# Attention sums from fp32 values and an fp32 one-hot instead of three bf16 parts

## The chip, the cores and the metric

The kernel runs on one core of a Trainium2 chip. The metric is the device time of one execution in microseconds (us), as the median of several runs.

## What is computed

A graph network of 6250 nodes with 48 features and 200000 edges. First come a normalisation and a gated message sum, then four attention layers, then one graph convolution. The change touches only the attention layers. Cut to what matters, one layer is:

```python
Q, K = _ln(h @ Wq[i], gq[i], bq[i]), _ln(h @ Wk[i], gk[i], bk[i])
score = (Q[src] * K[dst]).sum(-1) + 0.1 * (edge_attr * Q[src][:, :RBF]).sum(-1) + logm[dst]
smax = jax.ops.segment_max(score, src, num_segments=N)
es = jnp.exp(jnp.minimum(score - smax[src], 20.0))
denom = jax.ops.segment_sum(es, src, num_segments=N)
alpha = es / (denom[src] + 1e-10)
aggi = jax.ops.segment_sum(alpha[:, None] * (h[dst] @ Wm[i]), src, num_segments=N)
```

All of it is fp32. The sum over the edges of a node (`segment_sum` of `es * h[dst]` and of `es`) is the step that changes.

## The kernel before, in words

The edges are sorted by source node and packed into 456 groups of 512 edges (128 partitions by J = 4 columns); each group belongs to one block of 125 nodes. The attention loop works on pairs of groups: 228 pairs a layer, 912 in four layers. So a tile of a pair has GJ = 8 columns of edges on 128 partitions. Names: `oh2` is the bf16 one-hot of a pair (128 edges by 8 by 128 nodes), `ohT2` its transpose, `own` the query rows of the block, `row2` the gathered rows of the edges' far ends (`tab` and `rec` in the profile), `es` the exponentials, `fvals` the weighted values (8 by 49, `work` in the profile), `agg_bank` two PSUM banks (`p_agg`, `p_t`), `acc` the running sums.

The loop is a software pipeline written out by hand. Each engine has its own list of a step's work, run in order; engines meet only at semaphores. `run_pairs` runs the first 6 steps unrolled, then 36 turns of a hardware loop of 6 steps, and the last 6 steps unrolled. In step i:

- VectorE (lines 1810 to 1842), in this order: `products(i)` L1724, `higher(i-1)` L1735, `weigh(i-2)` L1784, `highest(i-1)` L1740, `scores(i)` L1730, `under(i-2)` L1790, `group_max(i-1)` L1745, `sums(i-3)` L1806 twice with `run_max` L1750 between, five operations on two columns (`high` to `low`, L1755 to L1775), `lowest(i-2)` L1795, `shifted(i-1)` L1780.
- ScalarE (lines 1951 to 1964): `highs(i-2)` L1944, four of the eight `mask(i)` L1932, `middles(i-2)` L1949, the other four `mask(i)`, `negative(i+1)` L1922, `exps(i-1)` L1937. `mask` writes, per column of edges, the score or -1e30 where the edge is not of the node. `higher(i)` needs all eight masks of pair i.
- TensorE (lines 2047 to 2056): `flip_tops(i-1)` L2023 (two fp32 transposes), `queries(i+1)` L2013, `gather_max(i-1)` L2032, `sums(i-2)` L2043.
- SyncE loads one-hots and query rows six pairs deep, GpSimd gathers `row2` by indirect DMA, also six deep.

The sums are exact in bf16 parts: `highs`, `under`, `middles`, `lowest` split the fp32 values into three bf16 tiles `v3`, and TensorE multiplies the bf16 one-hot with each: 8 by 3 matmuls of 128x128 by 128x49. An earlier stage of the kernel (L1448) already does such a sum with an fp32 one-hot and fp32 values, and its ScalarE copy of the one-hot to fp32 is L1404.

Of the kernel before, what the change touches and what calls it, by code (L numbers as in the profile page):

```python
# [7 lines left out]
BF16 = mybir.dt.bfloat16  # L8
ALU = mybir.AluOpType
ACT = mybir.ActivationFunctionType  # L10
# [7 lines left out]
J = 4  # L18
EG = P * J
# [6 lines left out]
G = 2  # L26
R = 6
KR = 4
CLIP = 485165195.4097903
PAIRS = NG // G  # L30
GJ = G * J
# [10 lines left out]
PARTS = 3  # L42
MW = PARTS * H + 2
VW = H + 1
# [63 lines left out]
def run_pairs(eng, body):  # L108

    rounds = (PAIRS - 1) // R  # L110
    for i in range(R):
        body(Pair(0, i), i)
    with eng.Fori(1, rounds) as t:
        for u in range(R):
            body(Pair(t, u), u)
    for i in range(rounds * R, PAIRS):
        body(Pair(0, i), i % R)
# [19 lines left out]
def at_least(i, k):  # L137

    return fixed(i) is None or fixed(i) >= k
# [12 lines left out]
def build(nc, x, src, dst, ea, weight, z, mult, Wq, gq, bq, Wk, gk, bk, Wm, Wu, go, bo,  # L152
          F1W, F1b, F2W, F2b, gn, bn, emb, adapt, W1, b1, out):
    ctx = ExitStack()
    with ctx:
# [6 lines left out]
        def sem(name):  # L162
            return ctx.enter_context(nc.semaphore(name))

        def dram(name, shape, dt=F32):
# [99 lines left out]
        rec_f = [rec_t[:, s * J * RG:(s + 1) * J * RG] for s in range(U)]  # L265
        rec_w = [t.rearrange("p (j c) -> p j c", j=J) for t in rec_f]
        ea_x = [rec_t[:, s * J * RBF:(s + 1) * J * RBF] for s in range(U)]
        v3 = [rec_t[:, s * 588:(s + 1) * 588].bitcast(BF16)
              .rearrange("p (k j c) -> p k j c", k=PARTS, j=GJ) for s in range(2)]
        row_f = [tab_t[:, s * J * KW:(s + 1) * J * KW] for s in range(U)]  # L270
        row = [t.rearrange("p (j c) -> p j c", j=J) for t in row_f]
        pair_f = ([tab_t[:, s * GJ * KW:(s + 1) * GJ * KW] for s in range(U // G)]
# [73 lines left out]
        agg_bank = [p_agg, p_t[1]]  # L346
# [4 lines left out]
        def bc(ap, shape):  # L351
            return ap.to_broadcast(shape)
# [1140 lines left out]
        l_arg = sem("l_arg")  # L1493
        l_es = sem("l_es")
        l_vals = sem("l_vals")
        l_vhi = sem("l_vhi")
        l_rest = sem("l_rest")
        l_vmid = sem("l_vmid")
        l_v3 = sem("l_v3")
        l_agg = sem("l_agg")  # L1500
        l_acc = sem("l_acc")
        w_end = sem("w_end")
# [67 lines left out]
        far3 = [three(flat_b, KW, HB), three(hots_t[:, :].bitcast(F32), KW, HB)]  # L1570
        own3 = [three(tab_t[:, :], QW, HB), three(rec_t[:, :], QW, HB)]
        fvals = [t.rearrange("p (j c) -> p j c", j=GJ) for t in vals]
        frest = [t.rearrange("p (j c) -> p j c", j=GJ) for t in rest]

        with nc.Block() as block:
            @block.sync
# [99 lines left out]
            def _(v):  # L1676
# [6 lines left out]
                with v.Fori(0, LAYERS) as l:  # L1683
# [97 lines left out]

                    def weigh(i, u):
                        v.wait_ge(l_es, i + base + 1)
                        v.scalar_tensor_tensor(out=fvals[u % 2], in0=bc(es[u][:, 0:GJ].unsqueeze(2), [P, GJ, VW]), scalar=CLIP,  # L1784
                                               in1=row2[u][:, :, H + 1:KW], op0=ALU.min, op1=ALU.mult).then_inc(l_vals, 1)

                    def under(i, u):
                        s = u % 2
                        v.wait_ge(l_vhi, i + base + 1)
                        v.tensor_tensor(frest[s], fvals[s], v3[s][:, 0], ALU.subtract).then_inc(l_rest, 1)  # L1790

                    def lowest(i, u):
                        s = u % 2
                        v.wait_ge(l_vmid, i + base + 1)
                        v.tensor_tensor(v3[s][:, 2], frest[s], v3[s][:, 1], ALU.subtract).then_inc(l_v3, 1)  # L1795

                    def sums(i, u, g):
                        if g == 0:
                            v.wait_ge(l_agg, i + base + 1)
                            if at_least(i, R):  # L1800
                                v.wait_ge(kept[u], SUMMED + before_pair(16, l, i))
                                v.sem_inc(held, 1)
                        else:
                            v.wait_ge(l_acc, G * (i + base) + g)
                        a = u * G + g
                        v.scalar_tensor_tensor(out=acc[a], in0=acc[(a - 1) % (G * R)],  # L1806
                                               scalar=es[u][:, GJ + g:GJ + g + 1], in1=agg_bank[u % 2][:, g * VW:(g + 1) * VW],
                                               op0=ALU.mult, op1=ALU.add).then_inc(l_acc, 1)

                    def step(i, u, now, one, two, three_):  # L1810
                        a, b, c = (u - 1) % R, (u - 2) % R, (u - 3) % R
                        if now:
                            products(i, u)
                        if one:
                            higher(i - 1, a)
                        if two:
                            weigh(i - 2, b)
                        if one:
                            highest(i - 1, a)
                        if now:  # L1820
                            scores(i, u)
                        if two:
                            under(i - 2, b)
                        if one:
                            group_max(i - 1, a)
                        if three_:
                            sums(i - 3, c, 0)
                        if one:
                            run_max(i - 1, a)
                        if three_:  # L1830
                            sums(i - 3, c, 1)
                        if one:
                            high(i - 1, a)
                            fall(i - 1, a)
                            under_high(i - 1, a)
                            middle(i - 1, a)
                            fallen(i - 1, a)
                            low(i - 1, a)
                        if two:
                            lowest(i - 2, b)  # L1840
                        if one:
                            shifted(i - 1, a)
                    run_pairs(v, lambda i, u: step(i, u, True, at_least(i, 1), at_least(i, 2), at_least(i, 3)))
# [32 lines left out]
            def _(act):  # L1876
                with act.Fori(0, LAYERS) as l:
# [57 lines left out]
                    def exps(i, u):  # L1935
                        act.wait_ge(l_arg, i + base + 1)
                        act.activation(es[u][:, :], arg[u][:, :], ACT.Exp).then_inc(l_es, 1)  # L1937

                    def highs(i, u):
                        s = u % 2  # L1940
                        act.wait_ge(l_vals, i + base + 1)
                        if at_least(i, 2):
                            act.wait_ge(l_agg, i + base - 1)
                        act.activation(v3[s][:, 0], fvals[s], ACT.Copy).then_inc(l_vhi, 1)  # L1944

                    def middles(i, u):
                        s = u % 2
                        act.wait_ge(l_rest, i + base + 1)
                        act.activation(v3[s][:, 1], frest[s], ACT.Copy).then_inc(l_vmid, 1)  # L1949

                    def step(i, u, now, one, two):
                        a, b = (u - 1) % R, (u - 2) % R
                        if two:
                            highs(i - 2, b)
                        if now:
                            mask(i, u, range(0, J))
                        if two:
                            middles(i - 2, b)
                        if now:
                            mask(i, u, range(J, GJ))  # L1960
                            if before(i + 1, PAIRS):
                                negative(i + 1, (u + 1) % R)
                        if one:
                            exps(i - 1, a)
                    negative(Pair(0, 0), 0)
                    run_pairs(act, lambda i, u: step(i, u, True, at_least(i, 1), at_least(i, 2)))
                    step(Pair(0, PAIRS), PAIRS % R, False, True, True)
                    step(Pair(0, PAIRS + 1), (PAIRS + 1) % R, False, False, True)
                    act.wait_ge(a_kept, l + 1)
                    act.sem_inc(held, 1)  # L1970
                    sums_of_blocks(act, 0, NB // 2, NB, a_sums)
# [6 lines left out]
            def _(pe):  # L1978
                with pe.Fori(0, LAYERS) as l:
# [55 lines left out]

                    def sums(i, u):
                        s = u % 2
                        pe.wait_ge(l_v3, i + base + 1)
                        if at_least(i, 2):
                            pe.wait_ge(l_acc, G * (i + base - 1))  # L2040
                        for j in range(GJ):
                            for k in range(PARTS):
                                mm = pe.matmul(agg_bank[s][:, j // J * VW:(j // J + 1) * VW], oh2[u][:, j, :], v3[s][:, k, j, :],  # L2043
                                               start=(j % J == 0 and k == 0), stop=(j % J == J - 1 and k == PARTS - 1))
                        mm.then_inc(l_agg, 1)

                    def step(i, u, now, one, two):
                        a, b = (u - 1) % R, (u - 2) % R
                        if one:
                            flip_tops(i - 1, a)  # L2050
                        if now and before(i + 1, PAIRS):
                            queries(i + 1, (u + 1) % R)
                        if one:
                            gather_max(i - 1, a)
                        if two:
                            sums(i - 2, b)
# [260 lines left out]
```

## Time and profile before

| | |
|---|---|
| median of 3 runs | 17343.56 us (17339.04 to 17360.29) |
| profiled execution | 17358.85 us, span 17357.1 us |
| PE / VectorE / ScalarE / GpSimd busy | 9736.7 / 9994.3 / 6749.0 / 5196.5 us |
| pairs in the attention loop, all layers | 912 |

How to read it: the busy times are sums over the whole program, whose stages have different limits. The attention loops of the four layers are some 1340 us each. So a change in them is to be read from one step of the loop, not from the totals. PE is TensorE, DVE VectorE, ACT ScalarE, POOL GpSimd, SP SyncE. PEclk is the granted TensorE clock as a share of 2.4 GHz.

### The profile page before, as it was taken

The numbers are of one execution on the slowest core, as the hardware profiler recorded it, in microseconds if no ns is written. First come the engines' busy times: TensorE is split into PE (matmuls) and PEld (weight loads), VectorE is DVE, ScalarE is ACT, GpSimd is POOL, SyncE is SP. The second block draws the span as 40 slices with busy tenths as digits, with TensorE's granted clock in tenths as the row PEclk, the third lists the DMA queues.
The fourth block names the chain that finished last, engine by engine and source line by source line (L and its number), as shares of the span: only waits on it lengthen the run. The fifth ranks groups of instructions, "written<-read, shape, count | busy, mean of one in ns | idle before, by whom it ended". The sixth has DMA issues, their size and how long they took to land. (4 is left out here: it accounts for less than half of the span.)

```text
span 17357.1 us, 511264 instructions
## 1 busy us (share of the span) xinstructions
PE 9736.7 (56%) x128847; PEld 8113.9 (47%) x128847; DVE 9994.3 (58%) x37024; ACT 6749.0 (39%) x18565; POOL 5196.5 (30%) x7101
## 2 busy tenths in 40 slices
PE   1488886667774555554555545555545555533332
PEld 1255555567774445553445544445544455531222
DVE  6766666667774138873158871168851188832344
ACT  0133333333331137761147741157731177722110
POOL 3377776533330013320023310023310033300154
PEclk7555555555555555555555555555555555555555
DMA  6344448986666876656876647776647766646534
GB/s 212 74 118 118 118 118 252 300 225 189 189 188 159 239 221 178 178 141 180 243 207 178 179 107 228 233 196 178 178 114 232 233 184 178 178 91 158 138 87 79
DMA packets 3657983, 3035.59 MB, mean 175 GB/s; under 512 B 1439811, under 2 KB 3442991, under 8 KB 3657507
## 3 DMA queue, kind: packets, MB, share of 16 engines
q1 hardware_dynamic: 2449069, 1415.81, 33.2%
q10 hardware_dynamic: 966544, 947.48, 16.9%
q0 software_dynamic: 242144, 669.65, 14.0%
q8 instruction: 98, 1.61, 0.0%
q14 instruction: 128, 1.05, 0.0%
HBM read 2047.98 MB, written 971.84 MB: 174 GB/s over the span
## 5 line engine op out<-in xcount | busy, mean ns | idle before, releaser
L1932 ACT ACTIVATE meta<-meta,score 128x128 f32<-128x128 bf16 x7296 | 2315.4, 388 | 249.6 <-DVE score L1730 249.6
L1666 POOL CAST idx<-unit_of 128x2 int32 (+1 forms) x912 | 170.0, 186 | 7009.3 <-SPq L1622 4663.1
L1062 POOL DMA_INDIRECT rec_d<-rec,idx x1564 | 1550.1, 991 | 716.1 <-issue 481.6
L1102 PE MATMUL p_t<-own,hots 125*128 125x98 bf16 x10944 | 1032.9, 279 | 1137.0 <-DMA rec<-xea_d 958.1
L1102 PEld LDWEIGHTS p_t<-own,hots 125*128 125x128 bf16 x10944 | 865.1, 138 | 1303.9 <-issue 1302.8
L2023 PE MATMUL p_mT<-ident,meta 128*128 128x128 f32 x1824 | 623.2, 445 | 1382.1 <-DVE meta L1740 1382.1
L1670 POOL DMA_INDIRECT tab<-xrow_d,idx x1216 | 1160.0, 954 | 701.1 <-POOL idx L1666 494.8
L1711 DVE SCALAR_TENSOR_TENSOR tab<-rec,p_t 128x160 f32<-128x160 f32 x912 | 293.8, 322 | 1784.2 <-PE p_t L1102 1784.2
L1102 PE MATMUL p_agg<-own,hots 125*128 125x98 bf16 (+1 forms) x8208 | 734.3, 273 | 611.1 <-DMA rec<-xea_d 318.6
L1448 PE MATMUL p_agg<-work,meta 128*128 128x49 f32 x3648 | 873.0, 414 | 354.7 <-DVE acc L1368 346.3
L1902 ACT ACTIVATE tab<-p_t 128x232 f32<-128x232 f32 x912 | 332.7, 365 | 1827.7 <-DVE tab L1711 1822.0
L1102 PE MATMUL p_mg<-own,hots 125*128 125x98 bf16 (+1 forms) x8208 | 735.0, 273 | 505.3 <-DMA rec<-xea_d 283.1
L1448 PEld LDWEIGHTS p_agg<-work,meta 128*128 128x128 f32 x3648 | 812.1, 328 | 391.2 <-issue 390.4
L2023 PEld LDWEIGHTS p_mT<-ident,meta 128*128 128x128 f32 x1824 | 263.1, 203 | 1499.4 <-issue 1478.1
L1102 PEld LDWEIGHTS p_agg<-own,hots 125*128 125x128 bf16 x8208 | 615.5, 137 | 741.2 <-issue 739.7
L1102 PEld LDWEIGHTS p_mg<-own,hots 125*128 125x128 bf16 x8208 | 616.7, 137 | 631.4 <-issue 628.9
L1090 DVE TENSOR_SCALAR hots<-row_iota,rec 128x128 bf16<-128x128 bf16 x3648 | 693.4, 263 | 373.4 <-DMA own<-ei_d 296.8
L1944 ACT ACTIVATE rec<-work 128x392 bf16<-128x392 f32 x912 | 483.4, 530 | 1074.6 <-DVE work L1784 1074.6
L2032 PE MATMUL p_mg<-parts,hots 125*128 125x1 bf16 x14592 | 486.4, 166 | 515.7 <-DVE parts L1775 514.0
L851 DVE SCALAR_TENSOR_TENSOR hots<-row_out,tab,below 128x128 bf16<-128x128 f32 (+3 forms) x1564 | 768.1, 547 | 0.0
L2032 PEld LDWEIGHTS p_mg<-parts,hots 125*128 125x128 bf16 x14592 | 436.6, 105 | 596.6 <-DVE parts L1775 594.6
L1670 POOL DMA_INDIRECT rec<-xrow_d,idx x608 | 580.0, 954 | 348.7 <-POOL idx L1666 247.3
(355 smaller groups left out, 26609.5 us busy)
## 6 DMA issues: line engine op xcount, KB each, us to landing
xrow_d<-tab ACTq DMA_DIRECT2D x1824, 196.0 KB
hots<-xohT_d ACTq DMA_DIRECT2D x1824, 128.0 KB
hots<-yohT_d SPq DMA_DIRECT2D x608, 256.0 KB
hots<-yoh_d SPq DMA_DIRECT2D x608, 256.0 KB
rec<-xea_d SPq DMA_DIRECT2D x1824, 80.0 KB
own<-far_d SPq DMA_DIRECT2D x1824, 73.5 KB
row_out<-keyT_d SPq DMA_DIRECT2D x391, 256.0 KB
rec<-rec_d SPq DMA_DIRECT2D x456, 182.0 KB
```

What stands on the lines that cost most here:

```text
L851: ins = v.scalar_tensor_tensor(out=equal(s, j)[0:w, :, 0:w], in0=keyT[u % KR][0:w, 0:j + 1, 0:w], scalar=keys[0:w, ds(i * J + j, 1)], in1= ...
L1062: pool.indirect_dma_start(out=rec_d[:, :], out_offset=bass.IndirectOffsetOnAxis(ap=idx[u][0:w, j:j + 1], axis=0), in_=rec_w[u][0:w, j, :], ...
L1090: ins = v.tensor_scalar(place[:, j, :], row_iota[:, :], tile[:, j, col:col + 1], None, ALU.is_equal)
L1102: mm = pe.matmul(bank[:, j * width:(j + 1) * width], hotT[0:NP, j * P:(j + 1) * P], table[0:NP, k * width:(k + 1) * width], start=(k == 0) ...
L1448: mm = pe.matmul(p_agg[:, 0:VW], ohf[u % S][:, j, :], gvals[u % 2][:, j, :], start=(j == 0), stop=(j == J - 1))
L1670: pool.indirect_dma_start(out=pair_f[u][:, g * J * KW:(g + 1) * J * KW], out_offset=None, in_=xrow_d[:, :], in_offset=bass.IndirectOffsetO ...
L1711: v.scalar_tensor_tensor(out=row[u][:, :, 0:RBF], in0=ea_x[u].rearrange("p (j c) -> p j c", j=J), scalar=0.1, in1=far_bank[u % 4][:, 0:J * ...
L1902: act.activation(row[u][:, :, RBF:KW], far_bank[u % 4][:, 0:J * KW].rearrange("p (j c) -> p j c", j=J)[:, :, RBF:KW], ACT.Copy).then_inc(x ...
L1932: act.activation(masked[s][:, j, :], neg[s][:, j, :], ACT.Identity, bias=score[u][:, j:j + 1]).then_inc(l_mask, 1)
L1944: act.activation(v3[s][:, 0], fvals[s], ACT.Copy).then_inc(l_vhi, 1)
L2023: mm = pe.transpose(p_mT[s][:, g * P:(g + 1) * P], tops[s][:, g, :], ident[:, :])
L2032: mm = pe.matmul(p_mg[:, j:j + 1], ohT2[u][0:NP, j * P:(j + 1) * P], parts[u % 2][:, j // J, k:k + 1], start=(k == 0), stop=(k == PARTS - 1))
```

## The change

The values are no longer split. ScalarE copies the bf16 one-hot of a pair to fp32 (`whole`, 1024 elements per partition, into the space of `big_a`, idle in this loop), and TensorE makes 8 fp32 matmuls of it with `fvals`. `under` and `lowest` on VectorE and `highs` and `middles` on ScalarE are gone. ScalarE's list of a step is new: masks 0 to 3, `exps(i-1)`, masks 4 to 7, `negative(i+1)`, `whole(i-1)`. `weigh` gets a wait for the matmuls that read the same `fvals` buffer two pairs before, and `sums` on VectorE one for its own earlier sums.

```diff
                     def weigh(i, u):
                         v.wait_ge(l_es, i + base + 1)
+                        if at_least(i, 2):
+                            v.wait_ge(l_agg, i + base - 1)
+                        v.sem_inc(held, 1)
...
-                    def under(i, u):
...
-                    def lowest(i, u):
...
                     def sums(i, u, g):
                         if g == 0:
                             v.wait_ge(l_agg, i + base + 1)
+                            if at_least(i, 1):
+                                v.wait_ge(l_acc, G * (i + base))
...
-                    def highs(i, u):
...
-                    def middles(i, u):
...
+                    def whole(i, u):
                         if at_least(i, 2):
                             act.wait_ge(l_agg, i + base - 1)
+                        act.sem_inc(held, 1)
+                        act.activation(whole_oh[u % 2], oh2[u], ACT.Copy).then_inc(l_whole, 1)
+
+                    def step(i, u, now, one):
+                        a = (u - 1) % R
                         if now:
                             mask(i, u, range(0, J))
+                        if one:
+                            exps(i - 1, a)
                         if now:
                             mask(i, u, range(J, GJ))
                             if before(i + 1, PAIRS):
                                 negative(i + 1, (u + 1) % R)
                         if one:
-                            exps(i - 1, a)
+                            whole(i - 1, a)
...
                     def sums(i, u):
                         s = u % 2
-                        pe.wait_ge(l_v3, i + base + 1)
+                        pe.wait_ge(l_vals, i + base + 1)
+                        pe.wait_ge(l_whole, i + base + 1)
                         if at_least(i, 2):
                             pe.wait_ge(l_acc, G * (i + base - 1))
                         for j in range(GJ):
-                            for k in range(PARTS):
-                                mm = pe.matmul(agg_bank[s][:, j // J * VW:(j // J + 1) * VW], oh2[u][:, j, :], v3[s][:, k, j, :],
-                                               start=(j % J == 0 and k == 0), stop=(j % J == J - 1 and k == PARTS - 1))
+                            mm = pe.matmul(agg_bank[s][:, j // J * VW:(j // J + 1) * VW], whole_oh[s][:, j, :], fvals[s][:, j, :],
+                                           start=(j % J == 0), stop=(j % J == J - 1))
```

ScalarE's instructions in a step of the hardware loop, before the change, from `exps` of one step to `negative` of the next (`meta` holds masks and negatives, `rec<-work` the bf16 parts):

```order
L1937 ACTIVATE es<-arg 128x10 [waits l_arg]
L1944 ACTIVATE rec<-work 128x392 [waits l_agg,l_vals]
L1927 REGISTER_ALU
L1932 ACTIVATE meta<-meta,score 128x128 [waits l_top,l_neg,l_score]
L1932 ACTIVATE meta<-meta,score 128x128 x3
L1949 ACTIVATE rec<-work 128x392 [waits l_rest]
L1932 ACTIVATE meta<-meta,score 128x128 x4
```

The same engine and place after the change (lines have moved: `mask` is L1919, `exps` L1924, `negative` L1909, `whole` L1930, which writes `big_a`):

```order
L1914 REGISTER_ALU
L1919 ACTIVATE meta<-meta,score 128x128 [waits l_top,l_neg,l_score]
L1919 ACTIVATE meta<-meta,score 128x128 x3
L1924 ACTIVATE es<-arg 128x10 [waits l_arg]
L1919 ACTIVATE meta<-meta,score 128x128 x4
L1907 ISA [waits key_in2]
L1909 ACTIVATE meta<-hots 128x1024 [waits l_mask]
L1930 ACTIVATE big_a<-hots 128x1024 [waits l_agg]
```

`exps`, which stood behind `negative` at the end of a step, now stands between the two halves of the masks, and it waits for `l_arg`, which `shifted` gives.

VectorE in a step after the change, from `products` to `group_max` (`higher` is L1731, `weigh` L1783, `highest` L1736, `scores` L1726, `group_max` L1741):

```order
L1720 TENSOR_TENSOR meta<-tab,p_x 128x392 [waits l_own]
L1729 REGISTER_ALU
L1731 TENSOR_TENSOR meta<-meta 128x2x256 [waits l_mask]
L1781 REGISTER_ALU [waits l_es]
L1783 SCALAR_TENSOR_TENSOR work<-es,rec 128x392 [waits l_agg]
L1736 TENSOR_TENSOR meta<-meta 128x256 [waits l_two]
L1726 TENSOR_REDUCE score<-meta 128x8 [waits l_prod]
L1741 TENSOR_REDUCE gmax<-p_mT 125x2 [waits l_mT]
```

`under` stood between the last two of these; nothing has taken its place.

## Rows read from the trace of the kernel before

**Rows 1.** Busy us by engine in two stretches, clock, DMA; last is the attention loop.
```profile
core 0: us, PE busy (x) PEld busy (x) DVE busy (x) ACT busy (x) POOL busy (x), PEclk, DMA share, GB/s
1000.00:2000.00 1000.00, 818.91 (x5384) 518.51 (x5382) 682.66 (x2887) 361.08 (x1347) 763.47 (x770) 0.50 0.47 118
6500.00:7600.00 1100.00, 652.62 (x13776) 586.64 (x13773) 955.82 (x3353) 827.30 (x2235) 389.27 (x559) 0.50 0.66 178
```

**Rows 2.** VectorE's waits in the first layer's loop: total us, times, longest.
```profile
DVE arg L1780 <- PE p_mg L2032: 96.0, 227, 0.9
DVE meta L1724 <- issue: 22.8, 37, 0.6
```

**Rows 3.** VectorE in time order, one step: start, length, line, idle before.
```profile
7001.26 0.16 DVE L1780 TENSOR_TENSOR arg<-score,p_mg 128x8 f32<-128x8 f32 x1 [0.42 <-PE p_mg L2032]
7001.56 0.56 DVE L1724 TENSOR_TENSOR meta<-tab,p_x 128x392 f32<-128x392 f32 x1
7002.04 0.68 DVE L1735 TENSOR_TENSOR meta<-meta 128x512 f32<-128x512 f32 x1
...
7003.12 0.42 DVE L1740 TENSOR_TENSOR meta<-meta 128x256 f32<-128x256 f32 x1
7003.45 0.55 DVE L1730 TENSOR_REDUCE score<-meta 128x8 f32<-128x392 f32 x1
7003.92 0.56 DVE L1790 TENSOR_TENSOR work<-work,rec 128x392 f32<-128x392 f32 x1
7004.40 0.42 DVE L1745 TENSOR_REDUCE gmax<-p_mT 125x2 f32<-125x256 f32 x1
...
7006.00 0.16 DVE L1775 TENSOR_TENSOR parts<-below_hi,parts 125x2 bf16<-125x2 f32 x1
7006.08 0.56 DVE L1795 TENSOR_TENSOR rec<-work,rec 128x392 bf16<-128x392 f32 x1
7007.06 0.16 DVE L1780 TENSOR_TENSOR arg<-score,p_mg 128x8 f32<-128x8 f32 x1 [0.42 <-PE p_mg L2032]
```

**Rows 4.** ScalarE in time order, the same step.
```profile
7001.02 1.04 ACT L1922 ACTIVATE meta<-hots 128x1024 bf16<-128x1024 bf16 x1
7001.97 0.20 ACT L1937 ACTIVATE es<-arg 128x10 f32<-128x10 f32 x1
...
7004.04 1.28 ACT L1932 ACTIVATE meta<-meta,score 128x128 f32<-128x128 bf16 x4 [0.28 <-DVE score L1730]
...
7005.64 1.26 ACT L1932 ACTIVATE meta<-meta,score 128x128 f32<-128x128 bf16 x4
```

**Rows 5.** TensorE in time order, the same step.
```profile
7001.09 1.16 PE L2043 MATMUL p_agg<-rec,hots 128*128 128x49 bf16 x24
7003.68 0.69 PE L2023 MATMUL p_mT<-ident,meta 128*128 128x128 f32 x2 [1.43 <-DVE meta L1740]
...
7006.22 0.80 PE L2032 MATMUL p_mg<-parts,hots 125*128 125x1 bf16 x24 [0.85 <-DVE parts L1775]
```

**Rows 6.** VectorE in the layer's second step, which has no L1790 and no L1795.
```profile
6389.67 0.42 DVE L1740 TENSOR_TENSOR meta<-meta 128x256 f32<-128x256 f32 x1
...
6390.88 0.42 DVE L1745 TENSOR_REDUCE gmax<-p_mT 125x2 f32<-125x256 f32 x1 [0.31 <-PE p_mT L2023]
...
6392.22 0.15 DVE L1775 TENSOR_TENSOR parts<-below_hi,parts 125x2 bf16<-125x2 f32 x1
6393.26 0.16 DVE L1780 TENSOR_TENSOR arg<-score,p_mg 128x8 f32<-128x8 f32 x1 [0.89 <-PE p_mg L2032]
```

**Rows 7.** ScalarE's exponential of the same layer's start.
```profile
6395.31 0.21 ACT L1937 ACTIVATE es<-arg 128x10 f32<-128x10 f32 x1
```

**Rows 8.** VectorE's next operation, which waited for it.
```profile
6395.55 0.57 DVE L1784 SCALAR_TENSOR_TENSOR work<-es,tab 128x392 f32<-128x392 f32 x1 [0.92 <-ACT es L1937]
```

**Rows 9.** The earlier stage's fp32 sums, TensorE in time order.
```profile
4702.42 1.92 PE L1448 MATMUL p_agg<-work,meta 128*128 128x49 f32 x8 [0.86 <-DVE acc L1368]
```

**Rows 10.** By line, whole program: that stage's one-hot copy, ns min/median/max.
```profile
L1404 ACT ACTIVATE meta<-hots x456: 629/630/632, 3689.9 to 5281.1; 128x512 f32<-128x512 bf16 x152
```

**Rows 11.** Page, costliest groups: count | busy us, mean ns | idle before.
```profile
L1944 ACT ACTIVATE rec<-work 128x392 bf16<-128x392 f32 x912 | 483.4, 530 | 1074.6 <-DVE work L1784 1074.6
```

More of the change, by code:

```diff
@@ L267, in build @@
         ea_x = [rec_t[:, s * J * RBF:(s + 1) * J * RBF] for s in range(U)]
-        v3 = [rec_t[:, s * 588:(s + 1) * 588].bitcast(BF16)
-              .rearrange("p (k j c) -> p k j c", k=PARTS, j=GJ) for s in range(2)]
+        whole_oh = [big_a_t[:, :, :].rearrange("p a b -> p (a b)")[:, s * G * EG:(s + 1) * G * EG].rearrange("p (j n) -> p j n", j=GJ)
+                    for s in range(2)]
         row_f = [tab_t[:, s * J * KW:(s + 1) * J * KW] for s in range(U)]
@@ L1495, in build @@
         l_vals = sem("l_vals")
[L1496 to L1499, printed above, removed]
+        l_whole = sem("l_whole")
         l_agg = sem("l_agg")
@@ L1572, in build @@
         fvals = [t.rearrange("p (j c) -> p j c", j=GJ) for t in vals]
-        frest = [t.rearrange("p (j c) -> p j c", j=GJ) for t in rest]
         with nc.Block() as block:
@@ L1783, in weigh @@
                         v.wait_ge(l_es, i + base + 1)
+                        if at_least(i, 2):
+                            v.wait_ge(l_agg, i + base - 1)
+                        v.sem_inc(held, 1)
                         v.scalar_tensor_tensor(out=fvals[u % 2], in0=bc(es[u][:, 0:GJ].unsqueeze(2), [P, GJ, VW]), scalar=CLIP,
                                                in1=row2[u][:, :, H + 1:KW], op0=ALU.min, op1=ALU.mult).then_inc(l_vals, 1)
-                    def under(i, u):
-                        s = u % 2
-                        v.wait_ge(l_vhi, i + base + 1)
-                        v.tensor_tensor(frest[s], fvals[s], v3[s][:, 0], ALU.subtract).then_inc(l_rest, 1)
-                    def lowest(i, u):
-                        s = u % 2
-                        v.wait_ge(l_vmid, i + base + 1)
-                        v.tensor_tensor(v3[s][:, 2], frest[s], v3[s][:, 1], ALU.subtract).then_inc(l_v3, 1)
                     def sums(i, u, g):
@@ L1821, in step @@
                             scores(i, u)
-                        if two:
-                            under(i - 2, b)
                         if one:
@@ L1838, in step @@
                             low(i - 1, a)
-                        if two:
-                            lowest(i - 2, b)
                         if one:
@@ L1937, in exps @@
                         act.activation(es[u][:, :], arg[u][:, :], ACT.Exp).then_inc(l_es, 1)
-                    def highs(i, u):
-                        s = u % 2
-                        act.wait_ge(l_vals, i + base + 1)
+                    def whole(i, u):
                         if at_least(i, 2):
                             act.wait_ge(l_agg, i + base - 1)
-                        act.activation(v3[s][:, 0], fvals[s], ACT.Copy).then_inc(l_vhi, 1)
-                    def middles(i, u):
[L1947 to L1954, printed above, removed]
+                        act.sem_inc(held, 1)
+                        act.activation(whole_oh[u % 2], oh2[u], ACT.Copy).then_inc(l_whole, 1)
+                    def step(i, u, now, one):
+                        a = (u - 1) % R
                         if now:
                             mask(i, u, range(0, J))
-                        if two:
-                            middles(i - 2, b)
+                        if one:
+                            exps(i - 1, a)
                         if now:
@@ L1963, in step @@
                         if one:
-                            exps(i - 1, a)
+                            whole(i - 1, a)
                     negative(Pair(0, 0), 0)
-                    run_pairs(act, lambda i, u: step(i, u, True, at_least(i, 1), at_least(i, 2)))
-                    step(Pair(0, PAIRS), PAIRS % R, False, True, True)
-                    step(Pair(0, PAIRS + 1), (PAIRS + 1) % R, False, False, True)
+                    run_pairs(act, lambda i, u: step(i, u, True, at_least(i, 1)))
+                    step(Pair(0, PAIRS), PAIRS % R, False, True)
                     act.wait_ge(a_kept, l + 1)
```

## Prediction

> **What bounds the kernel now.** I read first the busy times by stretch [rows 1]. In the attention loop VectorE is busy 955.82 of 1100 us, 87%, more than any other engine, so it looks like the bound. But the waits say something else too: once a step, 227 times a layer, VectorE stands still before L1780 for TensorE's `gather_max` [rows 2]. So the next view is one step in time order, on three engines. A step is the distance of two L1780, 7007.06 - 7001.26 = 5.80 us [rows 3]. It is a ring: `shifted` (L1780), `higher` (L1735), `highest` (L1740), TensorE's flip (L2023), `group_max` (L1745), the small operations down to `low` (L1775), TensorE's `gather_max` (L2032), `shifted` again. The reader should see two places where VectorE's work only fills time in which TensorE is awaited anyway:
>
> - From `highest` to `group_max` pass 4.40 - 3.12 = 1.28 us [rows 3]. TensorE's flip begins at 3.68 and is through at 4.37 [rows 5]; `group_max` begins at 4.40. `scores` and `under` lie inside.
> - From `low` to `shifted` pass 1.06 us [rows 3]. TensorE begins at 6.22 and is through at 7.02 [rows 5]; `shifted` begins at 7.06. `lowest` lies inside.
>
> The trace holds the proof in small: in a layer's second step neither `under` nor `lowest` exists. There the first distance is 6390.88 - 6389.67 = 1.21 us and the second 6393.26 - 6392.22 = 1.04 us, and the missing work shows as idle, 0.31 and 0.89 us [rows 6].
>
> **What is removed.** On VectorE `under` and `lowest`, 0.56 us each [rows 3], 912 times. By the rows just read they give back 1.28 - 1.21 = 0.07 us at the most and 0.02 at the most. In the loop the flip's end stands 0.03 us ahead of `group_max`, about the gap that any such wait leaves (0.04 us behind `gather_max`), so I take nothing for both, and keep 0.07 us for the range. On ScalarE `highs` (530 ns) goes [rows 11] and `middles` with it; ScalarE idles 1074.6 us before `highs` alone [rows 11], so this is worth nothing by itself.
>
> **What is added.** (a) ScalarE's `whole`, 1024 columns. `negative`, as large, takes 1.04 us [rows 4]; the earlier stage's copy of 512 columns to fp32 takes 0.63 us [rows 10], twice that is 1.26. (b) 8 fp32 matmuls in place of 24 bf16 ones: the earlier stage's 8 of the same shape take 1.92 us [rows 9], the 24 take 1.16 [rows 5], so 0.76 us more. (c) Waits of `weigh` and of VectorE's `sums` for matmuls that ended a step or more ago: nothing. Whether (a) and (b) matter depends on the slack in the new step, worked out below.
>
> **What is moved, and costs.** `exps(i-1)` waits for `shifted(i-1)`, the last thing in VectorE's step i. Until now it was last in ScalarE's list; now four masks of pair i stand behind it. The first thing but one in VectorE's next step, `higher(i)`, needs these masks. So a new piece enters the ring: shifted, exps, four masks, higher. Let S be the start of `shifted`:
>
> - `shifted` takes 0.16 us [rows 3]; ScalarE begins 0.04 behind what it waits for (L1730 ends 7004.00, the mask starts 7004.04) [rows 3, 4]. `exps` starts at S + 0.20.
> - `exps` lasts 0.20 us, and a ScalarE operation begins about 0.09 before the one ahead of it is over (7001.02 + 1.04 against 7001.97) [rows 4]. The masks start at S + 0.31.
> - Four masks last 1.26 us [rows 4]: S + 1.57.
> - VectorE follows ScalarE by 0.03 us (6395.31 + 0.21 against 6395.55) [rows 7, 8]. `higher` starts at S + 1.60.
>
> Before, `higher` started at S + 0.78 [rows 3]. That is 0.82 us more a step. Everything from `higher` to the next S is 5.02 us [rows 3] and stays, as shown above. A step becomes 6.62 us.
>
> **Is there slack for the rest?** In the new step `negative` may be dispatched 0.09 before the masks end, at S + 1.48, and takes 0.95 up to the next dispatch [rows 4]; `whole` as long or up to 1.26: it ends at S + 3.4 to 3.7. `scores` starts 1.41 behind `higher` [rows 3] and ends at S + 3.56, so the first four masks start at S + 3.6 or a little later and end by S + 5.0; the next `exps` comes at S + 6.82. `whole` could take 2.5 us before it cost anything. On TensorE the sums start at S - 0.17 [rows 3, 5] and end at S + 1.75; the next flip is wanted 1.64 us behind `higher` [rows 3, 5], at S + 3.24. There are 1.5 us to spare. VectorE's `sums` wants them at about S + 4.3. DMA is at 0.66 of its time with loads six pairs deep [rows 1], and a longer step asks less of it.
>
> **One thing is given back.** At each turn of the hardware loop VectorE loses time before `products` (L1724): 22.8 us in 37 places, 0.62 each, where an ordinary step has 0.14 (7001.42 to 7001.56) [rows 2, 3]. These 0.48 us lie between `shifted` and `higher`, where VectorE now waits 0.82 anyway. So they vanish.
>
> **The sum.** A turn of six steps: 6 x 0.82 - 0.48 = 4.44 us; 36 turns: 159.8. The other 11 of a layer's 227 steps with such masks: 11 x 0.82 = 9.0. A layer 168.8, four layers +675 us. The profiled execution took 17358.85 us, 15 more than the median; on the median of 17343.56 the sum gives 18019 us, 3.9% slower.
>
> **Unknown costs.** Whether an Exp and a mask overlap by 0.09 like other neighbours [rows 4] is not seen: if not, +0.09 x 908 = +82. ScalarE might wake 0.14 late, as TensorE does behind L1740 (3.54 to 3.68) [rows 3, 5], in place of 0.04: +91. In favour: 0.07 at the flip, -64, and 0.02 at `shifted`, -18. Together 17937 to 18192; both bad ends at once are unlikely, so the forecast's own range is 17930 to 18130.
>
> **Rivals.**
>
> *VectorE's lighter load shortens the step.* 1.12 us of 5.80 leave the busiest engine; their slots (0.48 from L1790 to L1745, and 0.56) would give 912 x 1.04 = -948, 16395 us. For it speaks the 87% [rows 1]. Against it: the second step of a layer, where both are missing and neither distance shrinks by more than 0.07 [rows 6], and the masks, which end 0.82 too late. It decides only if the masks behind `exps` end by S + 0.75. The Trainium skill (Perfetto Trace Analysis, Identifying the Most-Contended Engine) has the engine of highest occupancy optimised first; by that rule the result is this rival's. The trace agrees on which engine it is, not that the step follows its load.
>
> *The clock rises.* With fp32 sums TensorE is busier. If the granted clock went from 0.50 (1.2 GHz) to 2.4 GHz in the loop, flip and gather would be halved: `group_max` could follow `highest` by VectorE's own 0.80 us (`highest` to `under` [rows 3]), -0.48, and 0.80 us of L2032 shrink by 0.40. 675 - 908 x 0.88 = -124: 17220 us, faster. Against it: from 1000 to 2000 us PE is busy 82% of the time and the clock stays 0.50 [rows 1]; the new loop has some 4.3 us in 6.6, 64% (now 652.62 of 1100 us, 59%, or 3.5 us a step, and 0.76 more). The Trainium skill (TensorE: Matmul & The Clock Gate, What's actually happening) says that activity releases a throttle on this clock; this stretch does not bear that out for such a load.
>
> *The fp32 sums become late.* Were they unpipelined or slowed beyond 3.4 us (S - 0.17 to S + 3.24), the flip would wait. At 4.0 us: +0.6 x 908, 18560 us. Rows 9 give 1.92. The same size would come of a `whole` well over 2.5 us.
>
> *Gain and loss cancel.* If `under`'s 0.48 us came off after all, the step would grow by 0.34: 675 - 436, 17583 us, still slower. For no change at all, 0.74 us a step would have to be found, more than `under` has; there is little room for it.
>
> **How the numbers follow.** Forecast 0.80; the late sums or copy 0.07; partial gain 0.04; VectorE's load 0.05; the clock 0.02; no change 0.02. A measurement of this kernel can tell about 0.2%. Faster by more than that: 0.07; within it: 0.02; slower: 0.91. The range is the forecast's, widened to 17900 to 18150, since only the ends next to it are likely.
>
> **What would show it.** Right: a wait of some 0.8 us before `higher` (L1731) for ScalarE's masks in every step; `gmax` idle 0.4 us for the flip, `arg` idle 0.9 us for L2010; steps of 6.6 us and none longer at the turns; L1930 near 1.04 to 1.26 us; sums 1.9 us; VectorE busy about 61% in the loop (87% of 5.9 us less 1.12, over 6.6); other stages unchanged; clock 0.50. Wrong: masks that end before VectorE wants them, a flip that waits for the sums, or a granted clock above 0.50.

## The result, and the profile after

The changed kernel takes 18055.95 us (18053.22 to 18067.99, 4 runs) against 17345.96 us (4 runs): ratio 1.041, 95% interval 1.0392 to 1.0428. That is 710 us more, where 675 were forecast (18019, range 17900 to 18150). The profiled execution's span is 18056.0 us, 698.9 more than before. Of all the runs in this document one, the fourth of the first experiment, fell into a slower state (19171.59 us, mean granted clock 0.389 for 0.508); the ratios leave it out.

The page of the kernel after, line by engine and three groups (count | busy us, mean ns | idle before and who ended it):

```profile
PE 11813.7 (65%) x121551; PEld 10310.6 (57%) x121551; DVE 9282.5 (51%) x35200; ACT 6839.7 (38%) x17653; POOL 5216.0 (29%) x7101
...
L2021 PE MATMUL p_agg<-work,big_a 128*128 128x49 f32 x7296 | 1654.4, 414 | 0.0
...
L1731 DVE TENSOR_TENSOR meta<-meta 128x512 f32<-128x512 f32 x912 | 631.5, 692 | 616.6 <-ACT meta L1919 616.5
...
L1924 ACT ACTIVATE es<-arg 128x10 f32<-128x10 f32 x912 | 193.2, 212 | 1787.6 <-DVE arg L1776 1787.6
```

VectorE has 712 us less to do and the kernel is 710 us longer. `higher` (L1731), which never waited, now waits 616.6 us for the masks, and `exps` (L1924) waits 1787.6 us for `shifted`. The same two stretches as in [rows 1], by windows:

```profile
1000.00:2000.00 1000.00, 819.80 (x5391) 518.69 (x5390) 682.14 (x2883) 360.95 (x1346) 765.58 (x770) 0.50 0.44 118
6500.00:7600.00 1100.00, 952.63 (x10866) 916.00 (x10865) 716.29 (x2633) 750.44 (x1815) 344.73 (x494) 0.50 0.57 157
```

The early stretch is as it was. In the attention loop VectorE fell from 87% to 65% busy (61% were forecast), and TensorE rose from 59% to 87%, not to the 64% of the prediction. VectorE's waits in that window (total us, times, longest), which answer to [rows 2]:

```profile
DVE arg L1776 <- PE p_mg L2010: 147.5, 165, 0.9
DVE meta L1731 <- ACT meta L1919: 110.0, 165, 0.8
DVE gmax L1741 <- PE p_mT L2001: 65.6, 165, 0.4
DVE meta L1720 <- issue: 17.6, 28, 0.6
```

Two of the four waits stand where the removed operations were: the wait before `arg` grew from 0.42 to 0.89 us, and 0.40 appeared before `gmax`. One step on VectorE, in time order, answers to [rows 3]:

```profile
7000.87 0.16 DVE L1776 TENSOR_TENSOR arg<-score,p_mg 128x8 f32<-128x8 f32 x1 [0.89 <-PE p_mg L2010]
7001.16 0.56 DVE L1720 TENSOR_TENSOR meta<-tab,p_x 128x392 f32<-128x392 f32 x1
7002.48 0.69 DVE L1731 TENSOR_TENSOR meta<-meta 128x512 f32<-128x512 f32 x1 [0.75 <-ACT meta L1919]
...
7003.56 0.42 DVE L1736 TENSOR_TENSOR meta<-meta 128x256 f32<-128x256 f32 x1
...
7004.85 0.43 DVE L1741 TENSOR_REDUCE gmax<-p_mT 125x2 f32<-125x256 f32 x1 [0.40 <-PE p_mT L2001]
...
7007.51 0.16 DVE L1776 TENSOR_TENSOR arg<-score,p_mg 128x8 f32<-128x8 f32 x1 [0.90 <-PE p_mg L2010]
```

From `shifted` to `higher` pass 1.61 us (forecast 1.60, before 0.78), from `highest` to `group_max` 1.29 (before 1.28), and a step is 6.64 us (forecast 6.62). ScalarE's step beside it:

```profile
7001.07 0.21 ACT L1924 ACTIVATE es<-arg 128x10 f32<-128x10 f32 x1 [1.94 <-DVE arg L1776]
7001.18 1.26 ACT L1919 ACTIVATE meta<-meta,score 128x128 f32<-128x128 bf16 x4
7002.35 1.04 ACT L1909 ACTIVATE meta<-hots 128x1024 bf16<-128x1024 bf16 x1
7003.30 1.04 ACT L1930 ACTIVATE big_a<-hots 128x1024 f32<-128x1024 bf16 x1
```

`exps` starts 0.20 behind `shifted`, the masks 0.11 later, and they end at 7002.44, 0.04 ahead of `higher`. The copy costs what `negative` costs. TensorE's step answers to [rows 5]:

```profile
7000.69 3.63 PE L2021 MATMUL p_agg<-work,big_a 128*128 128x49 f32 x16
7004.13 0.68 PE L2001 MATMUL p_mT<-ident,meta 128*128 128x128 f32 x2
```

Here something else came than was forecast. The 8 fp32 matmuls of a pair stand in the trace as 16 records and fill 3.44 us up to the flip, without a gap. The prediction gave them 1.92 and TensorE 1.5 us to spare. In fact nothing is left: `highest` is over at 7003.98, the flip starts 0.15 later, as it did before by 0.14, and just then TensorE is free. So from this trace alone two causes can stand behind the 6.64 us: the order on ScalarE, and the fp32 sums. The experiments take them apart.

At a turn of the hardware loop, VectorE:

```profile
7020.79 0.16 DVE L1776 TENSOR_TENSOR arg<-score,p_mg 128x8 f32<-128x8 f32 x1 [0.89 <-PE p_mg L2010]
7021.58 0.56 DVE L1720 TENSOR_TENSOR meta<-tab,p_own 128x392 f32<-128x392 f32 x1 [0.63 <-issue]
7022.40 0.69 DVE L1731 TENSOR_TENSOR meta<-meta 128x512 f32<-128x512 f32 x1 [0.25 <-ACT meta L1919]
...
7024.77 0.42 DVE L1741 TENSOR_REDUCE gmax<-p_mT 125x2 f32<-125x256 f32 x1 [0.40 <-PE p_mT L2001]
7025.33 0.27 DVE L1797 SCALAR_TENSOR_TENSOR acc<-acc,es,p_t 128x49 f32<-128x49 f32 x1
...
7027.66 0.16 DVE L1776 TENSOR_TENSOR arg<-score,p_mg 128x8 f32<-128x8 f32 x1 [0.90 <-PE p_mg L2010]
```

`products` comes 0.50 late, and `higher` starts 1.61 behind `shifted` all the same: this part of the turn's cost hides in the wait for the masks. The step still takes 6.87 us, 0.23 more than the others. The rest lies behind `group_max` (L1741): the next operation, `sums` (L1797), starts 0.56 us behind it here and 0.34 in an ordinary step (7004.85 to 7005.19).

### The profile page after: what moved, and what is told of

Read it like the earlier page. It is cut to its first block and busy times, and to the rows that moved or that the text cites. A ratio compares the mean times of both kernels' runs of the same rounds, so it can differ in the third digit from the quotient of the medians.

```text
span 18056.0 us, 497552 instructions
## 1 busy us (share of the span) xinstructions
PE 11813.7 (65%) x121551; PEld 10310.6 (57%) x121551; DVE 9282.5 (51%) x35200; ACT 6839.7 (38%) x17653; POOL 5216.0 (29%) x7101
## 3 DMA queue, kind: packets, MB, share of 16 engines
q14 instruction: 127, 1.04, 0.0%
## 5 line engine op out<-in xcount | busy, mean ns | idle before, releaser
L1919 ACT ACTIVATE meta<-meta,score 128x128 f32<-128x128 bf16 x7296 | 2314.8, 388 | 156.9 <-DVE score L1726 72.7
L2021 PE MATMUL p_agg<-work,big_a 128*128 128x49 f32 x7296 | 1654.4, 414 | 0.0
L2021 PE MATMUL p_t<-work,big_a 128*128 128x49 f32 x7296 | 1654.3, 414 | 0.0
L2021 PEld LDWEIGHTS p_t<-work,big_a 128*128 128x128 f32 x7296 | 1591.5, 330 | 0.0
L2021 PEld LDWEIGHTS p_agg<-work,big_a 128*128 128x128 f32 x7296 | 1591.3, 330 | 0.0
L1448 PE MATMUL p_agg<-work,meta 128*128 128x49 f32 x3648 | 872.9, 414 | 355.0 <-DVE acc L1368 346.1
L1448 PEld LDWEIGHTS p_agg<-work,meta 128*128 128x128 f32 x3648 | 812.0, 327 | 391.5 <-issue 390.1
L1731 DVE TENSOR_TENSOR meta<-meta 128x512 f32<-128x512 f32 x912 | 631.5, 692 | 616.6 <-ACT meta L1919 616.5
L1924 ACT ACTIVATE es<-arg 128x10 f32<-128x10 f32 x912 | 193.2, 212 | 1787.6 <-DVE arg L1776 1787.6
```

The costliest lines, as they stand in the source:

```text
L1448: mm = pe.matmul(p_agg[:, 0:VW], ohf[u % S][:, j, :], gvals[u % 2][:, j, :], start=(j == 0), stop=(j == J - 1))
L1731: v.tensor_tensor(four[:, :, 0:2, :], four[:, :, 0:2, :], four[:, :, 2:4, :], ALU.max).then_inc(l_two, 1)
L1919: act.activation(masked[s][:, j, :], neg[s][:, j, :], ACT.Identity, bias=score[u][:, j:j + 1]).then_inc(l_mask, 1)
```

## The experiments

All ratios are to the kernel before on the same chip, with the 95% interval. In the first four experiments the kernel before took 17378.08 us, 0.2% more than the 17343.56 from which their expected times were reckoned, and in the last three 17354.71 us. So an expected time is to be compared through the ratio: those of the third and fourth are met by the ratio, though the times lie 12 and 35 us above what was expected.

### The order alone

```diff
                         if two:
                             middles(i - 2, b)
+                        if one:
+                            exps(i - 1, a)
                         if now:
                             mask(i, u, range(J, GJ))
                             if before(i + 1, PAIRS):
                                 negative(i + 1, (u + 1) % R)
-                        if one:
-                            exps(i - 1, a)
```

> The kernel before with one edit: exps stands between the two halves of the masks, as in the change; the three bf16 parts stay. Theory A (the order is a cause that suffices by itself): higher starts 1.60 us behind shifted in place of 0.78, a step is 6.6 us, the time 18020 us (17950 to 18100). Theory C (the fp32 sums on TensorE are the only cause): the step stays 5.8 us and the time within 17300 to 17380 us.

Measured: 18070.92 us, ratio 1.0394 (1.0373 to 1.0415). VectorE in time order:

```profile
7000.53 0.16 DVE L1780 TENSOR_TENSOR arg<-score,p_mg 128x8 f32<-128x8 f32 x1 [0.42 <-PE p_mg L2032]
...
7002.14 0.69 DVE L1735 TENSOR_TENSOR meta<-meta 128x512 f32<-128x512 f32 x1 [0.75 <-ACT meta L1932]
...
7007.18 0.16 DVE L1780 TENSOR_TENSOR arg<-score,p_mg 128x8 f32<-128x8 f32 x1 [0.42 <-PE p_mg L2032]
```

With bf16 sums of 1.16 us and all of VectorE's work in place, moving one 0.2 us operation ahead of four others costs the whole loss: 1.61 us from `shifted` to `higher`, 6.65 us a step. Theory C, that only the fp32 sums cost time, falls.

### The fp32 sums alone

```diff
-                        if one:
-                            exps(i - 1, a)
                         if now:
                             mask(i, u, range(J, GJ))
                             if before(i + 1, PAIRS):
                                 negative(i + 1, (u + 1) % R)
                         if one:
+                            exps(i - 1, a)
                             whole(i - 1, a)
```

> The changed kernel with one edit: exps stands behind negative again, ahead of whole; the fp32 sums stay. Theory A as the prediction had it (sums of 1.9 us, TensorE with 1.5 us to spare): the loss is gone, 17280 to 17345 us. Theory B (both causes, side by side: the trace after shows 16 matmul records of 3.43 us in all between gather and flip, so TensorE is free only at shifted + 3.25 us while the flip would be wanted at shifted + 2.42): higher no longer waits for masks, but the flip waits 0.83 us for the sums, a step is again 6.6 us and the time 18030 us (17980 to 18080). Theory C expects the same as B.

Measured: 18076.75 us, ratio 1.04 (1.0382 to 1.0417). VectorE, then TensorE, in time order:

```profile
7003.15 0.16 DVE L1776 TENSOR_TENSOR arg<-score,p_mg 128x8 f32<-128x8 f32 x1 [0.89 <-PE p_mg L2009]
...
7003.93 0.68 DVE L1731 TENSOR_TENSOR meta<-meta 128x512 f32<-128x512 f32 x1
...
7005.00 0.42 DVE L1736 TENSOR_TENSOR meta<-meta 128x256 f32<-128x256 f32 x1
...
7007.09 0.42 DVE L1741 TENSOR_REDUCE gmax<-p_mT 125x2 f32<-125x256 f32 x1 [1.20 <-PE p_mT L2000]
```

```profile
7002.98 3.63 PE L2020 MATMUL p_agg<-work,big_a 128*128 128x49 f32 x16
7006.40 0.65 PE L2000 MATMUL p_mT<-ident,meta 128*128 128x128 f32 x2
```

`higher` is back at 0.78 behind `shifted`, but `highest`, over at 7005.42, waits for its flip until TensorE has worked off the sums at 7006.40; `group_max` idles 1.20 us. The prediction's theory (A, with 1.5 us to spare on TensorE) falls too; theory B holds. The flip starts 0.98 behind the end of `highest` in place of 0.14, that is 0.84 us late, about as much as the order costs (0.83); and since the two causes lie side by side in a step, the change pays only once.

### bf16 sums, the change's order kept

`weigh` writes its values rounded once to bf16, and TensorE makes 8 bf16 matmuls with them, so the middle and low parts are left out.

```diff
-        fvals = [t.rearrange("p (j c) -> p j c", j=GJ) for t in vals]
+        fvals = [t.bitcast(BF16)[:, 0:GJ * VW].rearrange("p (j c) -> p j c", j=GJ) for t in vals]
...
-                            mm = pe.matmul(agg_bank[s][:, j // J * VW:(j // J + 1) * VW], whole_oh[s][:, j, :], fvals[s][:, j, :],
+                            mm = pe.matmul(agg_bank[s][:, j // J * VW:(j // J + 1) * VW], oh2[u][:, j, :], fvals[s][:, j, :],
```

> The changed kernel, order kept, but weigh writes its values rounded once to bf16 and TensorE makes 8 bf16 matmuls with the bf16 one-hot (the middle and low parts are left out; whole still runs and is waited for, but not read). Sums take about 0.4 us. Theories A and B: the order holds the step at 6.6 us, 18020 us (17950 to 18060). Theory C: 5.8 us, 17250 to 17350 us.

Measured: 18071.99 us, ratio 1.0399 (1.0381 to 1.0416). TensorE, and VectorE's wait:

```profile
7002.97 0.68 PE L2001 MATMUL p_mT<-ident,meta 128*128 128x128 f32 x2 [2.94 <-DVE meta L1736]
...
7006.39 0.49 PE L2021 MATMUL p_agg<-work,big_b 128*128 128x49 bf16 x8
```

```profile
DVE meta L1731 <- ACT meta L1919: 110.5, 165, 0.8
```

The sums fell from 3.44 us to 0.49 and the time did not move.

### Both undone

Both edits above at once; the middle and low parts are left out here too.

> Both edits at once: the changed kernel with values rounded once to bf16 and 8 bf16 matmuls (middle and low parts left out), and exps behind negative. Neither the order nor the sums hold the step; what is left of the change is that under and lowest are gone from VectorE. Theories A and B: they lay in TensorE's shadow, so 5.7 to 5.8 us a step and 17270 to 17345 us. Theory D (VectorE's load sets the step, 1.04 us of slots less): 16400 to 16950 us.

Measured: 17379.93 us against 17378.08, ratio 1.0 (0.9991 to 1.001). VectorE:

```profile
7001.69 0.16 DVE L1776 TENSOR_TENSOR arg<-score,p_mg 128x8 f32<-128x8 f32 x1 [0.90 <-PE p_mg L2009]
...
7004.83 0.42 DVE L1741 TENSOR_REDUCE gmax<-p_mT 125x2 f32<-125x256 f32 x1 [0.40 <-PE p_mT L2000]
...
7007.50 0.16 DVE L1776 TENSOR_TENSOR arg<-score,p_mg 128x8 f32<-128x8 f32 x1 [0.90 <-PE p_mg L2009]
```

What is left of the change is that VectorE has two operations a step less (`under` and `lowest`), and that ScalarE's parts have given way to the copy; TensorE's sums are shorter too, 0.49 us for 1.16. All this gives back nothing: 5.81 us a step, the work replaced by idle of 0.40 and 0.48 us more. This settles that the two lay in TensorE's shadow.

### The fp32 sums placed where TensorE idles

From here on no work is taken away; it is placed otherwise. 6 matmuls stay ahead of the flip, 2 go behind `queries`; VectorE's `sums` comes one step later, and `exps` is last.

```diff
+LATE = 2
...
-                            sums(i - 3, c, 0)
+                            sums(i - 4, c, 0)
...
                         if now and before(i + 1, PAIRS):
                             queries(i + 1, (u + 1) % R)
+                        if three_:
+                            late_sums(i - 3, (u - 3) % R)
                         if one:
                             gather_max(i - 1, a)
```

> The changed kernel with exps behind negative, and the fp32 sums of a pair split on TensorE: 6 of the 8 matmuls behind the gather (2.6 us), the last 2 (0.86 us) a step later between queries and gather, where TensorE idled 0.86 us; VectorE adds the sums one step later. Nothing else is changed and no work is saved. Theory B (what holds the second experiment's step is only that 3.43 us stand ahead of the flip): TensorE is free for the flip at shifted + 2.39 and it is wanted at + 2.42, so the step is 5.8 us again and the ratio to before 0.995 to 1.003. If fp32 sums cost by something else (their total on TensorE, or contention), it stays at 1.03 to 1.04.

Measured: 17399.74 us against 17354.71, ratio 1.0025 (1.0016 to 1.0035). TensorE:

```profile
7005.83 2.77 PE L2025 MATMUL p_t<-work,big_a 128*128 128x49 f32 x12
7008.43 0.69 PE L2002 MATMUL p_mT<-ident,meta 128*128 128x128 f32 x2
7008.90 1.21 PE L1992 MATMUL p_x<-own,hots 125*128 125x49 bf16 x24
7009.94 1.07 PE L2025 MATMUL p_t<-work,big_a 128*128 128x49 f32 x4
7010.97 0.80 PE L2011 MATMUL p_mg<-parts,hots 125*128 125x1 bf16 x24
```

The flip at 7008.43 follows the 6 matmuls without a wait. The same fp32 sums cost 0.25% instead of 4%. It was not their total but that 3.44 us stood ahead of the flip.

### The same, with products in VectorE's wait

`LATE = 3`, and on VectorE `products(i + 1)` between `low` and `shifted`:

```diff
-                        if now:
-                            products(i, u)
                         if one:
                             higher(i - 1, a)
...
+                        if now and before(i + 1, PAIRS):
+                            products(i + 1, (u + 1) % R)
                         if one:
                             shifted(i - 1, a)
```

> The same with 5 matmuls ahead of the flip and 3 behind queries, and products of the next pair put between low and shifted on VectorE, into the 0.9 us in which it waits for the gather. Theory: the VectorE path from shifted to higher falls from 0.78 to about 0.3 us, the flip could come at + 1.94, TensorE is free at + 1.97 and then runs almost without a gap (5.57 us of issue a step): step 5.6 us, ratio 0.98 to 0.992. If VectorE's wait cannot be used so, the ratio stays at 1.00 or above.

Measured: 17137.33 us, ratio 0.9873 (0.9856 to 0.9889). By windows, the attention loop:

```profile
6500.00:7600.00 1100.00, 1097.23 (x12840) 1078.69 (x12840) 838.88 (x3118) 887.47 (x2143) 408.02 (x585) 0.50 0.69 186
```

There are 195 steps in the window, 5.64 us each. TensorE is busy 1097 of 1100 us and waits for no other engine in them, while VectorE still waits for it before `group_max` (94.4 us) and `shifted` (67.4 us). So TensorE is the bound now.

### The kernel before, with products in VectorE's wait

The last edit alone, behind `lowest`, on the kernel before.

> The kernel before with one edit: products of the next pair between lowest and shifted, in the 0.42 us in which VectorE waits for the gather. bf16 parts stay, TensorE has room. Theory: lowest and products together fill the 1.06 us of the gather, the step falls by 0.4 to 0.48 us, to 5.3 to 5.4 us; ratio 0.974 to 0.98. Rival: ScalarE's exps and highs (which come behind negative) then hold weigh, and less than 0.2 us are won: 0.99 to 1.0.

Measured: 16922.44 us against 17354.71, ratio 0.975 (0.9734 to 0.9766), the fastest version. VectorE, and the window:

```profile
7000.98 0.16 DVE L1780 TENSOR_TENSOR arg<-score,p_mg 128x8 f32<-128x8 f32 x1
7001.09 0.69 DVE L1735 TENSOR_TENSOR meta<-meta 128x512 f32<-128x512 f32 x1
...
7006.33 0.16 DVE L1780 TENSOR_TENSOR arg<-score,p_mg 128x8 f32<-128x8 f32 x1
```

```profile
6500.00:7600.00 1100.00, 713.08 (x15048) 641.00 (x15046) 1037.48 (x3660) 903.32 (x2441) 426.60 (x610) 0.50 0.73 194
```

`shifted` waits no more, `higher` follows it by 0.11 us, a step is 5.35 us, and VectorE is busy 94%. In the window it waits for no other engine; its only idle time on the list of waits is 14.6 us at the turns. Here its load does bound the step. The three bf16 parts, with TensorE at 65%, leave more room than the fp32 sums.

## Why the prediction was right, and where it was not

- **What is removed gives nothing back.** Right, and shown: ratio 1.0 (0.9991 to 1.001) with both causes undone. The reading that carried it was the second step of a layer, where the operations are missing and the distances stay [rows 6].
- **The moved exps costs 0.82 us a step.** Right: 0.83 (1.61 for 0.78), in the change and with the order alone. The unseen overlap of an Exp and a mask is there: 0.21 us long, the mask 0.11 behind its start.
- **The turn's cost vanishes.** Nearly: 0.23 us of it stay in that step, where 0.17 were implied (before, the step at the turn took 6.45, 0.65 more than the others, of which 0.48 were to vanish). The sign of being right that asked for no longer steps at the turns is therefore not met. Over 144 turns the 0.06 us too many are some 9 us.
- **`whole` has slack.** Right: 1.04 us, and ScalarE then idles 1.94 us before `exps`.
- **The fp32 sums have 1.5 us of slack.** Wrong. The step that failed is term (b), which gave the 8 fp32 matmuls of a pair the 1.92 us of the earlier stage: [rows 9] counts 8 records, but that stage makes only J = 4 matmuls a group; an fp32 matmul stands in the trace as two. L1448 has 3648 records for 456 groups, which says the same (page of the kernel before, below). The 1.92 us were those of 4 matmuls; a pair's 8 take 3.44 us up to the next instruction. With that figure the sum would have shown TensorE free at `shifted` + 3.27 and the flip wanted at + 3.24: no slack. The time came out right by luck here: this second cause, 0.84 us by itself, is covered by the first to within 0.03 us, and the third experiment, without it, is as slow. The rival of late sums had a chance of 0.07 and was to begin at 3.4 us; the 3.44 measured lie on that very edge.

```profile
L1448 PE MATMUL p_agg<-work,meta 128*128 128x49 f32 x3648 | 873.0, 414 | 354.7 <-DVE acc L1368 346.3
```

- **VectorE's share.** 65% came for 61%: the prediction took off 1.12 us a step, the full length of both operations. But each overlaps its neighbours (L1790 starts 0.08 us before L1730 ends, and L1745 0.08 before L1790 ends [rows 3]), so less busy time went than that.
- **The size.** 35 us of 710 were missed. From the first to the last `weigh` of a layer it took 1335.3 us before (6395.5 to 7730.8) and takes 1512.1 after:

```profile
L1783 DVE SCALAR_TENSOR_TENSOR work<-es,rec x76: 557/559/566, 6422.0 to 7908.2; 128x392 f32<-128x392 f32 x76
```

  (the first one, on the other buffer, starts at 6396.1). That is 176.8 a layer for 168.8 forecast, 32 in four layers: 0.02 us in each of 864 looped steps, 17 us, and 9 us at the turns make up 26 of them; where the other 6 lie is open.
- **The rivals.** VectorE's lighter load falls with the fourth experiment: there it is busy 790.57 us of the window's 1100, 72% for 87%, and the time is the same. The rule of the Trainium skill (Perfetto Trace Analysis, Identifying the Most-Contended Engine) named the busiest engine rightly, and yet taking work off it gave nothing; the last experiment, which fills its waits, gave 2.5%. The clock did not rise: 0.50 in the loop before and after.

## What to carry to other kernels

In a loop that several engines share, follow the ring from an operation to itself in the next step, and for each operation that a change moves ask what stands behind it in its engine's list and who waits for that: here 0.2 us of exponential, put ahead of four masks, cost 4%. Work on the busiest engine that lies inside another engine's wait is free to do and worth nothing to remove; move other work into such a wait. When two causes lie side by side, undoing either one alone changes nothing, so undo each alone and both together, and count a group's records against the loops of the code before taking a time from it.

## What the runs showed of the hardware

An fp32 matmul of 128x128 by 128x49 is recorded as two, with two weight loads (L2021 has 14592 records for 7296 matmuls), a 128x128 fp32 transpose as one (L2023, 912 pairs of two):

```profile
L2023 PE MATMUL p_mT<-ident,meta 128*128 128x128 f32 x1824 | 623.2, 445 | 1382.1 <-DVE meta L1740 1382.1
```

At the granted clock of 0.50 a new fp32 matmul started every 0.43 us (3.44 / 8). From the first start to the last end the 8 of a pair take 3.63 us, the 24 bf16 ones 1.16: three times as long for the same sums.

With TensorE busy 1097.23 of 1100 us the granted clock stayed at 0.50, that is 1.2 GHz. The Trainium skill (TensorE: Matmul & The Clock Gate, What's actually happening) has activity release the throttle; this stretch, the densest of those shown here, does not bear that out. The start of the kernel before goes the other way round; by windows (us, PE busy, PEclk, DMA share, GB/s):

```profile
50.00:100.00 50.00, 0.00 (x0) 1.00 1.04 354
150.00:200.00 50.00, 14.94 (x305) 0.86 1.04 350
200.00:300.00 100.00, 45.81 (x928) 0.50 0.64 214
```

The granted clock was 1.00 while TensorE stood idle, and fell to 0.50 once it had begun to work. Later it was in part above 0.50 at moderate load: 0.56 on average from 3500 to 3700 us, with TensorE busy 104.78 of 200 us. Why it stays low in the loop is open.
